# Filler transposes on TensorE at the seams of a six-stage decoder kernel, and a last group of tokens added and stored in smaller lots

## Chip, cores and metric

One NeuronCore of a Trainium2 chip. The metric is the device time of one execution in microseconds, lower is better.

## What is computed

Two pre-norm decoder layers on 64 sequences of 64 tokens, width 128 (4096 tokens, 32 tiles of 128 tokens). Each of six steps is `x = x + f(layernorm(x))`:

```
x = x + L0_attn(ln(x))     # complex diagonal state-space scan, 64 states, output weights
x = x + L0_xattn(ln(x), ctx, ctx)   # 16 heads of 8, softmax over the 64 context rows of the sequence
x = x + L0_ffn(ln(x))      # x + 2 shared experts + top 2 of 8 experts (128 -> 512 -> 128, exact gelu)
x = x + L1_attn(ln(x))     # retention, 8 heads, keys 64, values 128, rotary, decay, group norm, silu gate
x = x + L1_xattn(ln(x), ctx, ctx)   # as above, with projected queries, keys and values
x = x + L1_ffn(ln(x))      # top 2 of 8 experts with biases, tanh gelu
```

All in float32.

## The kernel before

Each step is one stage (a phase): state-space, attention 0, feed-forward 0, retention, attention 1, feed-forward 1. X stays in SBUF. A stage is one block in which every engine runs its own instruction list in order and waits on semaphores; at a stage's end all engines meet (line 110 in the profile's releasers), then the next begins. So a seam is the tail of one stage, where the last tiles run through a chain of engines, and the head of the next, where VectorE and GpSimd first make the row statistics (`RowStatistics`: mean and variance on VectorE, the power -1/2 on GpSimd in lots of tiles) before a normalised tile (`xn`) exists.

Inside a stage the tiles are software-pipelined by hand: `skewed` calls `step` with the part of tile s, s-1, s-2 and so on, each for another step of the computation; after the last tile, `depth` steps more drain the pipeline with fewer parts alive (`live`).

- `ssm_phase`: 8 groups of 4 tiles. TensorE's last step (s = N = 8) waits for `z_cos` (VectorE) and `z_sin` (GpSimd) of the last group, then does 12 products into `bank_o` (lines 521 to 523).
- `attention`: a tile's scores (line 894), softmax on VectorE and ScalarE, 8 transposes of the probabilities (920), ScalarE's copy of them (861), 16 products with v (909), VectorE's division (802), GpSimd's addition to X (769). LAG is 1 in attention 0 and 2 in attention 1. It has fillers at its head already: `warm` transposes the identity into an unused part of a PSUM bank, 32 times before the first tile, then 8, 8, 8, 6, 6.
- `ffn_phase`: at its head TensorE runs `warm(WARM_START)`, 16 fillers (line 1975), then for every tile a transpose of `xn` (1983), which ScalarE copies (1925), and the gate product (1987). VectorE makes the top-2 routing and the lists of rows from it. In feed-forward 0 (`ffn0`) TensorE does six units of the two shared experts meanwhile (`SharedExperts`, lines 1410 and 1423). Then 71 slot tiles of expert work follow: a gather by GpSimd's indirect DMA (1658), products (2056, 2067), a store of the results (1630), and at the end a gather of each token's two result rows (1671), which VectorE adds to X with the gate weights (`add_rows`, 1609), in groups of 4 tiles. In feed-forward 0 the remaining shared units stand behind the expert work. In feed-forward 1 (`ffn1`, `last`) SP stores X to the output in 8 lots of 4 tiles (1639). Its 80 fillers behind the routing's prefix product, and 2 and 24 more, are there already.
- `retention_phase`: tile parts on TensorE are, in order of a step: query and key projection (1243 to 1247), their transposes (1277), the output product of tile s-3 (1291, 8 products, two instruction records each), value projection, scores (1315), the transpose of the next `xn` (1322), the gate projections (1254 to 1256), the transposes of the normed tile (1342), the products with v (1352).

A float32 product shows as two records in the profile, a transpose as one.

## Time and profile before

| | us |
|---|---|
| median of 3 executions | 1178.07 |
| the three | 1187.37, 1178.07, 1177.08 |
| profiled execution | 1190.92 |
| its span | 1189.1 |
| TensorE busy in it | 1086.3 (91%) |
| VectorE busy in it | 792.0 (67%) |
| ScalarE busy in it | 648.1 (55%) |
| GpSimd busy in it | 565.2 (48%) |
| mean granted clock of TensorE, as a share of full | 0.954 |

The span runs from the first to the last instruction of the profiled execution; the time of an execution has some 2 us more around it. The profiled execution is not one of the three. The granted clock has two levels here, 0.50 (1.2 GHz) and 1.00 (2.4 GHz); a value in between is a window with a change in it.

### The profile page before, as it was taken

What the parts mean: (1) busy time and instruction counts of PE and PEld (TensorE: products, weight loads), DVE (VectorE), ACT (ScalarE), POOL (GpSimd) and SP (SyncE); (2) the same over time, 40 slices, a digit from 0 to 9 for tenths busy, and PEclk for the clock granted to TensorE, in tenths of its full rate; (3) what the DMA queues carried; (4) which work ended last, traced back from release to release, by engine and by line L of the source; (5) the groups of instructions that cost most, each with busy time, mean ns of one, the idle gap of its engine ahead of it and who ended that gap; (6) DMA issues with size and microseconds to landing.
All of it is one profiled execution on the core that took longest, in us unless ns stands there. A gap on an engine that the chain in (4) does not pass through costs nothing. (4 is left out here: it accounts for less than half of the span.)

```text
span 1189.1 us, 30833 instructions
## 1 busy us (share of the span) xinstructions
PE 1086.3 (91%) x11280; PEld 910.5 (77%) x11280; DVE 792.0 (67%) x1772; ACT 648.1 (55%) x1175; POOL 565.2 (48%) x540
## 2 busy tenths in 40 slices
PE   6979999999999999699999999998799987999980
PEld 4766666778999977578888888887567767899980
DVE  6776998562322343368888888887488977766772
ACT  4515777484566534155566666665378752466540
POOL 4762332205665576375433333333334440777775
PEclk9999999599999999899999999999899988999995
DMA  8005220201223231100000000000011015233442
GB/s 207 10 11 194 55 57 23 88 2 45 79 76 78 75 113 43 42 11 2 0 0 0 0 0 0 0 0 1 5 24 19 18 60 193 66 90 85 95 113 81
DMA packets 59533, 61.30 MB, mean 52 GB/s; under 512 B 12240, under 2 KB 48464, under 8 KB 58928
## 3 DMA queue, kind: packets, MB, share of 16 engines
q1 hardware_dynamic: 49904, 42.18, 12.0%
q0 software_dynamic: 8640, 17.71, 6.2%
q8 instruction: 58, 0.95, 0.3%
q14 instruction: 35, 0.29, 0.1%
q10 hardware_dynamic: 896, 0.17, 0.1%
HBM read 42.33 MB, written 15.60 MB: 49 GB/s over the span
## 5 line engine op out<-in xcount | busy, mean ns | idle before, releaser
L1658 POOL DMA_INDIRECT f_xn<-f_xn_rows,f_source x142 | 136.1, 958 | 142.5 <-DVE f_source L1822 79.0
L2056 PE MATMUL f_bank<-f_xT,f_w_tile 128*128 128x128 f32 x1136 | 151.2, 276 | 0.0
L1671 POOL DMA_INDIRECT f_rows<-f_slots_y,f_slots x128 | 123.2, 963 | 56.9 <-issue 37.5
L2067 PE MATMUL f_bank<-f_w_down,f_hidden 128*128 x1136 | 149.5, 275 | 0.0
L2056 PEld LDWEIGHTS f_bank<-f_xT,f_w_tile 128*128 128x128 f32 x1136 | 139.4, 193 | 0.0
L2067 PEld LDWEIGHTS f_bank<-f_w_down,f_hidden 128*128 128x128 f32 x1136 | 138.0, 192 | 0.0
L1079 POOL TENSOR_TENSOR ret_rstd<-ret_var,ret_minus_half 128x8 f32<-128x8 f32 x32 | 52.7, 1647 | 157.6 <-DVE ret_var L1119 157.2
L909 PEld LDWEIGHTS a_mixed_psum<-a_v_diag,a_probT 128*64 128x64 f32 x2048 | 65.8, 138 | 59.1 <-ACT a_probT L861 43.6
L769 POOL TENSOR_TENSOR X<-X,a_mixed 128x128 f32<-128x128 f32 x64 | 29.2, 456 | 154.7 <-DVE a_mixed L802 151.3
L810 DVE TENSOR_REDUCE a_top<-a_scores 128x16 f32<-128x1024 f32 x64 | 78.3, 1224 | 32.2 <-PE a_scores L894 30.9
L1952 ACT ACTIVATE f_w_tile<-f_w_up 128x512 f32 x142 | 87.6, 619 | 20.2 <-DVE f_owner L1847 18.4
L861 ACT ACTIVATE a_probT<-a_probT_psum 128x1024 f32<-128x1024 f32 x64 | 65.5, 1024 | 56.2 <-PE a_probT_psum L920 56.2
L1082 POOL TENSOR_TENSOR ret_qk<-ret_qk,ret_turned 128x1024 f32<-128x1024 f32 x32 | 76.4, 2388 | 31.5 <-DVE ret_turned L1141 31.5
L1896 DVE COPY f_y_out<-f_bank 128x128 f32<-128x128 f32 x71 | 20.6, 291 | 92.7 <-PE f_bank L2067 92.7
L813 DVE TENSOR_TENSOR a_prob<-a_scores,a_top 128x1024 f32<-128x1024 f32 x64 | 78.3, 1224 | 2.2
L909 PE MATMUL a_mixed_psum<-a_v_diag,a_probT 128*64 128x18 f32 x2048 | 71.3, 212 | 7.8 <-ACT a_probT L861 5.3
L1962 ACT ACTIVATE f_hidden<-f_before_gelu 128x512 f32<-128x512 f32 x71 | 44.9, 632 | 61.2 <-DVE f_before_gelu L1881 61.2
L1962 ACT ACTIVATE f_hidden<-f_bank 128x512 f32<-128x512 f32 x71 | 42.4, 597 | 58.7 <-PE f_bank L2056 58.7
L1291 PE MATMUL ret_ps<-ret_wo,ret_gated 128*128 128x128 f32 x512 | 68.6, 290 | 4.9 <-DVE ret_gated L1111 4.8
L920 PE MATMUL a_probT_psum<-ident,a_prob 128*128 128x128 f32 x512 | 69.9, 280 | 2.9 <-ACT a_prob L835 2.9
L1204 ACT ACTIVATE ret_v<-ret_ps 128x512 f32<-128x512 f32 x64 | 38.3, 598 | 58.0 <-PE ret_ps L1247 57.5
L1291 PEld LDWEIGHTS ret_ps<-ret_wo,ret_gated 128*128 128x128 f32 x512 | 62.8, 200 | 8.5 <-DVE ret_gated L1111 7.0
(290 smaller groups left out, 2699.4 us busy)
## 6 DMA issues: line engine op xcount, KB each, us to landing
f_slots_y<-f_y_out SPq DMA_DIRECT2D x70, 128.0 KB, 1.9
a_v_rows<-in_ctx SPq DMA_DIRECT2D x16, 256.0 KB, 4.0
f_xn_rows<-f_xn SPq DMA_DIRECT2D x16, 256.0 KB, 6.6
f_w_up<-in_f_up SPq DMA_DIRECT2D x1, 2560.0 KB, 8.9
f_w_down<-in_f_down SPq DMA_DIRECT2D x1, 2560.0 KB, 15.4
f_xn<-f_xn_rows,f_source POOLq DMA_INDIRECT x142, 2.6
X<-in_x SPq DMA_DIRECT2D x4, 512.0 KB, 6.3
kv_ctxT<-in_ctxT SPq DMA_DIRECT2D x8, 256.0 KB, 5.7
```

The lines of the kernel that those rows point to most:

```text
L810: dve.tensor_reduce(top[b][:], bank_s[b][:], AXIS.X, ALU.max).then_inc(S["top_ready"], 1)
L813: dve.tensor_tensor(prob[b][:], bank_s[b][:], top[b][:].unsqueeze(2).to_broadcast([P, HEADS, SEQ]), ALU.subtract)\
L909: last = pe.matmul(bank_o[64 * row:64 * row + 64, 18 * hp:18 * hp + 18], probT[b][:, hp, 64 * row:64 * row + 64], v_diag[octet][:, 2 * (tu ...
L920: last = pe.transpose(bank_t[:, hp, :], prob[b][:, 2 * hp:2 * hp + 2, :].rearrange("p h t -> p (h t)"), g.ident[:])
L1082: pool.tensor_tensor(qk[k % 2][:], qk[k % 2][:], turned[k % 2][:], ALU.add)\
L1291: last = pe.matmul(ps_vg[:, 0:D], gated[b][:, h, :], wo[:, h, :], start=(h == 0), stop=(h == H - 1))
L1658: pool.indirect_dma_start(out=x_in[:, s % RING, :], out_offset=None, in_=xn_rows[:, :], in_offset=bass.IndirectOffsetOnAxis(ap=source[:, s ...
L1671: pool.indirect_dma_start(out=rows[m % len(rows)][:, t, n, :], out_offset=None, in_=slots_y[0:whole[part] * P, :], in_offset=bass.Indirect ...
L1952: nc.scalar.activation(w_tile[s % W_RING][:].unsqueeze(1), w_up[:, bass.ds(expert + E0, 1), :], ACT.Copy)\
L1962: nc.scalar.activation(hidden[m % 3][:].rearrange("p j t -> p (j t)"), before_gelu[m % 3][:].rearrange("p j t -> p (j t)") if biased else ...
L2056: last = pe.matmul(bank_h[m % 3][:, j * P:(j + 1) * P], w_tile[m % W_RING][:, j * P:(j + 1) * P], xT[m % 3][:], start=True, stop=True)
L2067: last = pe.matmul(bank_y[m % 2][:, 0:D].unsqueeze(1), hidden[m % 3][:, j, :], w_down[:, bass.ds(expert + E0, 1), j, :], start=(j == 0), s ...
```

## The change

- State-space: 20 transposes of the identity ahead of the last wait for z (s == N).
- Attention, both: 8 and 14 fillers in the last two drain steps, after the place of the scores and before the product with v; 14 more behind the last step.
- Feed-forward, both: WARM_START from 16 to 28. In feed-forward 0, 20 fillers behind the last shared unit.
- Retention: 24 fillers at the head of TensorE's list; 10 and 20 ahead of the waits of the last two output products; 12 ahead of the wait of the last normed transposes.
- Feed-forward 1, the last group of 4 tiles: each tile's two gathers count on a semaphore of their own (3 more are made), VectorE adds a tile as soon as its two rows have landed (`add_last_rows`), and SP stores the last 4 tiles as two lots of 2 (`OUT_LOTS`). SP's last waits for the expert result stores (`stores_done`) stay in feed-forward 0 only.

```diff
--- before.py
+++ after.py
@@ -70,7 +70,7 @@
         self.stored = ctx.enter_context(nc.semaphore("stored"))
         self.phase_ctx, self.phase_sems = None, []
         self.landed = [[ctx.enter_context(nc.semaphore(f"rows_landed{k}")), 0] for k in range(24)]
-        self.gathered = [[ctx.enter_context(nc.semaphore(f"rows_gathered{k}")), 0] for k in range(8)]
+        self.gathered = [[ctx.enter_context(nc.semaphore(f"rows_gathered{k}")), 0] for k in range(8 + GROUP - 1)]
         self.X = self.sbuf("X", [P, TILES, D])
         self.stats = self.sbuf("stats", [P, TILES, 6])
         self.mean = self.sbuf("mean", [P, TILES])
@@ -512,6 +512,9 @@
                     m = s - 1
                     if m >= 0:
+                        if s == N:
+                            for _ in range(20):
+                                pe.transpose(bank_t[:, 0:P], g.ident[:], g.ident[:])
                         pe.wait_ge(S["z_cos_ready"], m + 1)
                         pe.wait_ge(S["z_sin_ready"], m + 1)
                         need(pe, S["x_updated"], m)
@@ -725,7 +728,7 @@
         LAG = 2 if projected else 1
         N, UNROLL = TILES, 2 * OTILES
-        WARM = (32, 8, 8, 8, 6, 6)
+        WARM, WARM_LAST, WARM_END = (32, 8, 8, 8, 6, 6), (8, 14), 14
         SHIFTED_AT = UNROLL - 3
         def warm(pe, count):
@@ -896,6 +899,8 @@
                                                  k_diag[octet][dims, :, 2 * (turn % OTILES) + row, :],
                                                  start=True, stop=True)
                         last.then_inc(S["scores_in_psum"], 1)
+                    if not live(s - LAG, N) and s > LAG:
+                        warm(pe, WARM_LAST[s - LAG - N])
                     m, b, turn = s - LAG - 2, (k - LAG) % 2, k - LAG - 2
                     if live(m, N):
                         octet = (turn // OTILES) % 2
@@ -922,6 +927,7 @@
                                                 g.ident[:])
                         last.then_inc(S["probT_in_psum"], 1)
                 skewed(pe, N, LAG + 2, step, UNROLL)
+                warm(pe, WARM_END)
 R_HEADS, R_KEY, R_VAL = 8, 64, 128
@@ -1256,6 +1262,12 @@
                         last = pe.matmul(out, wg_high[:, cols], x_low[which][:], start=False, stop=True)
                     return last
+                def warm(bank, count):
+                    for _ in range(count):
+                        pe.transpose(bank[:, 0:P], g.ident[:], g.ident[:])
+
+                warm(ps_t, 24)
+
                 def step(i, k):
                     ahead, even = UNROLL * i + k, k % 2
@@ -1283,6 +1295,8 @@
                     if live(m, N):
                         if isinstance(m, int) and m == 0:
                             pe.wait_ge(S["loaded"], 16 * 6)
+                        if isinstance(m, int) and m >= N - 2:
+                            warm(ps_qk, 10 * (m - N + 3))
                         pe.wait_ge(S["gated_ready"], m + 1)
                         pe.wait_ge(S["gate_ready"], m + 2 if live(s, N) else min(m + 2, N))
                         if not live(s, N):
@@ -1330,6 +1344,8 @@
                             last = gates(b, ((k - 1) // 2) % 2, part)
                         last.then_inc(S["gate_in_psum"], 1)
                     m, b = s - 2, (k - 2) % 4
+                    if isinstance(m, int) and m == N - 1:
+                        warm(ps_qk, 12)
                     if live(m, N):
                         pe.wait_ge(S["normed_ready"], m + 1)
                         if live(s - 1, N):
@@ -1444,6 +1460,9 @@
         x = self.g.X[:, GTILES * n:GTILES * (n + 1), :]
         dve.tensor_tensor(x, self.bank_y[n % 2][:].rearrange("p (t d) -> p t d", d=D), x, ALU.add)\
             .then_inc(self.y_added, 1)
+
+
+OUT_LOTS = [(GTILES * m, GTILES * (m + 1)) for m in range(GROUPS - 1)] + [(TILES - GTILES, TILES - 2), (TILES - 2, TILES)]
 def ffn_phase(g, name, spec):
@@ -1559,7 +1578,7 @@
         stored = [g.sem(f"{name}_y_stored{k}") for k in range(Y_RING)]
         added = [g.sem(f"{name}_added{n}") for n in range(TOP_K)]
         landed, landed_base = g.transfer_sems(g.landed, [size for _, size in lots])
-        gathered, gathered_base = g.transfer_sems(g.gathered, [TOP_K * GTILES] * GROUPS)
+        gathered, gathered_base = g.transfer_sems(g.gathered, [TOP_K * GTILES] * (GROUPS - 1) + [TOP_K] * GTILES)
         bc = lambda ap: ap[:].unsqueeze(2).to_broadcast(by_token)
         per_token = lambda ap: ap[:].unsqueeze(1).to_broadcast(by_token)
@@ -1597,8 +1616,12 @@
             n, half = quarter // 2, quarter % 2
+            if quarter == 0 and m == GROUPS - 1:
+                for k in range(GTILES):
+                    dve.wait_ge(gathered[m + k], gathered_base[m + k] + 16 * TOP_K)
+            elif quarter == 0:
+                dve.wait_ge(gathered[m], gathered_base[m] + 16 * TOP_K * GTILES)
             if quarter == 0:
-                dve.wait_ge(gathered[m], gathered_base[m] + 16 * TOP_K * GTILES)
                 if shared:
                     dve.wait_ge(shared.y_added, m + 1)
             elif quarter == 2:
@@ -1608,6 +1631,20 @@
                 x = g.X[:, tile, :]
                 dve.scalar_tensor_tensor(out=x, in0=rows[m % len(rows)][:, t, n, :], scalar=pair[:, n, tile:tile + 1], in1=x,
                                          op0=ALU.mult, op1=ALU.add).then_inc(added[n], 1)
+
+        def add_last_rows(dve):
+
+
+            m = GROUPS - 1
+            for t in range(GTILES):
+                tile = GTILES * m + t
+                x = g.X[:, tile, :]
+                dve.wait_ge(gathered[m + t], gathered_base[m + t] + 16 * TOP_K)
+                for n in range(TOP_K):
+                    if n:
+                        dve.wait_ge(added[0], tile + 1)
+                    dve.scalar_tensor_tensor(out=x, in0=rows[m % len(rows)][:, t, n, :], scalar=pair[:, n, tile:tile + 1],
+                                             in1=x, op0=ALU.mult, op1=ALU.add).then_inc(added[n], 1)
         def stores_done(eng, upto):
@@ -1634,12 +1671,13 @@
                     following.sync(sp)
                 sp.wait_ge(S["rows_stored"], 16 * GROUPS)
                 if spec["last"]:
-                    for m in range(GROUPS):
-                        sp.wait_ge(added[1], GTILES * (m + 1))
-                        sp.dma_start(g.out.rearrange("(i p) d -> p i d", p=P)[:, GTILES * m:GTILES * (m + 1), :],
-                                     g.X[:, GTILES * m:GTILES * (m + 1), :]).then_inc(g.stored, 16)
-                    sp.wait_ge(g.stored, 16 * GROUPS)
-                stores_done(sp, len(stores))
+                    for begin, end in OUT_LOTS:
+                        sp.wait_ge(added[1], end)
+                        sp.dma_start(g.out.rearrange("(i p) d -> p i d", p=P)[:, begin:end, :], g.X[:, begin:end, :])\
+                            .then_inc(g.stored, 16)
+                    sp.wait_ge(g.stored, 16 * len(OUT_LOTS))
+                else:
+                    stores_done(sp, len(stores))
             @block.gpsimd
             def _(pool):
@@ -1671,7 +1709,7 @@
                             pool.indirect_dma_start(
                                 out=rows[m % len(rows)][:, t, n, :], out_offset=None, in_=slots_y[0:whole[part] * P, :],
                                 in_offset=bass.IndirectOffsetOnAxis(ap=slots[:, n, tile:tile + 1], axis=0))\
-                                .then_inc(gathered[m], 16)
+                                .then_inc(gathered[m + t if m == GROUPS - 1 else m], 16)
             @block.vector
             def _(dve):
@@ -1910,7 +1948,9 @@
                         following.low(dve)
                     if shared and m >= FIRST_UNITS // 2:
                         add_shared(m)
-                    if m >= len(ADDED_AT):
+                    if m == GROUPS - 1 and spec["last"]:
+                        add_last_rows(dve)
+                    elif m >= len(ADDED_AT):
                         for quarter in range(4):
                             add_rows(dve, m, quarter)
                     if not spec["last"]:
@@ -2072,9 +2112,11 @@
                         collect(front + HOT_LATER.index(s - 1))
                 if shared:
                     shared.tensor(pe, FIRST_UNITS, 2 * GROUPS)
-
-
-WARM_START, WARM_COUNT, WARM_BETWEEN, WARM_UP = 16, 80, 2, 24
+                    for _ in range(20):
+                        pe.transpose(bank[0][:, 0:P], g.ident[:], g.ident[:])
+
+
+WARM_START, WARM_COUNT, WARM_BETWEEN, WARM_UP = 28, 80, 2, 24
 def ffn0(g, weights, held):
```

## Rows read from the trace of the kernel before

**Rows 1.** Page of the profile: span, and the granted clock in 40 slices
```profile
span 1189.1 us, 30833 instructions
...
PEclk9999999599999999899999999999899988999995
```

**Rows 2.** Windows of 1 us, attention 0 head: busy us of each engine, PEclk, DMA
```profile
86.00:87.00 1.00, 0.00 (x0) 0.00 (x0) 0.00 (x0) 0.00 (x0) 0.35 (x1) 0.56 0.00 0
...
93.00:94.00 1.00, 0.81 (x8) 0.57 (x6) 0.00 (x0) 0.15 (x1) 1.00 (x1) 1.00 1.05 451
```

**Rows 3.** Timeline, state-space tail and attention 0 head: start, us, engine, line, [idle before]
```profile
81.11 0.46 PE L521 MATMUL ssm_bank<-ssm_w_cos,ssm_z_cos 128*128 128x128 f32 x2 [2.74 <-POOL ssm_z_sin L456]
...
87.24 6.46 PE L734 MATMUL a_xT_psum<-ident 128*128 128x128 f32 x32 [3.22 <-PEq L110]
...
90.38 0.49 ACT L854 ACTIVATE a_xn<-X,a_shift,rstd 128x128 f32<-128x128 f32 x1 [13.88 <-DVE a_shift L786]
```

**Rows 4.** Timeline, attention 1 head, weight loads of the 32 fillers already there
```profile
844.43 3.48 PEld L734 LDWEIGHTS a_xT_psum<-ident 128*128 128x128 f32 x32 [1.57 <-issue]
```

**Rows 5.** Timeline, attention 0 tail and feed-forward 0 head
```profile
208.27 1.11 PE L909 MATMUL a_mixed_psum<-a_v_diag,a_probT 128*64 128x18 f32 x32 [1.11 <-ACT a_probT L861]
...
211.50 2.80 PE L1975 MATMUL f_bank<-ident 128*128 128x128 f32 x16 [2.12 <-PEq L110]
...
214.43 8.47 DVE L1694 TENSOR_SCALAR f_xn<-X,mean,rstd 128x128 f32<-128x128 f32 x32 [1.83 <-POOL rstd L159]
```

**Rows 6.** Timeline, feed-forward 0, first shared units
```profile
232.50 8.99 PE L1410 MATMUL f_bank<-f_xnT,f_w_up 128*128 128x512 f32 x16
...
245.81 3.60 PE L1410 MATMUL f_bank<-f_xnT,f_w_up 128*128 128x512 f32 x8
```

**Rows 7.** Windows of 10 us, feed-forward 0 head
```profile
220.00:230.00 10.00, 10.00 (x58) 10.00 (x58) 3.10 (x14) 5.13 (x19) 0.00 (x0) 0.50 0.33 120
```

**Rows 8.** Timeline, feed-forward 1 head
```profile
971.97 3.27 PEld L1975 LDWEIGHTS f_bank<-ident 128*128 128x128 f32 x16 [2.31 <-issue]
...
977.17 8.83 ACT L1925 ACTIVATE f_xnT<-f_bank 128x128 f32<-128x128 f32 x29 [0.54 <-PE f_bank L1983]
```

**Rows 9.** Timeline, feed-forward 1, end of the gate stage
```profile
992.16 0.43 DVE L1720 TENSOR_TENSOR f_both<-f_chosen 128x256 f16<-128x256 f32 x1
992.65 0.10 PEld L1995 LDWEIGHTS f_bank<-f_both,f_before 128*128 128x128 f16 x1 [6.31 <-DMA f_b_down<-in_L_ffn_b]
```

**Rows 10.** Timeline, retention head
```profile
494.36 0.21 DVE L141 TENSOR_TENSOR mean<-stats 128x32 f32<-128x32 f32 x1 [0.74 <-PEq L110]
...
498.07 0.47 PE L1322 MATMUL ret_ps<-ident,ret_xn 128*128 128x128 f32 x1 [8.58 <-ACT ret_xn L1222]
...
499.24 0.79 PE L1243 MATMUL ret_ps<-ret_wqk_high,ret_x_high 128*128 128x512 f32 x1 [0.69 <-DVE ret_x_low L1167]
...
502.28 1.23 DVE L1130 TENSOR_TENSOR ret_qk<-ret_ps,ret_cos 128x1024 f32<-128x1024 f32 x1 [3.10 <-PE ret_ps L1247]
```

**Rows 11.** Timeline, retention tail
```profile
821.20 2.05 PE L1291 MATMUL ret_ps<-ret_wo,ret_gated 128*128 128x128 f32 x16
...
831.54 1.64 POOL L1079 TENSOR_TENSOR ret_rstd<-ret_var,ret_minus_half 128x8 f32<-128x8 f32 x1 [7.34 <-DVE ret_var L1119]
...
834.10 1.21 DVE L1148 TENSOR_TENSOR ret_normed<-ret_ps,ret_rstd 128x1024 f32<-128x1024 f32 x1
...
839.37 3.78 PE L1291 MATMUL ret_ps<-ret_wo,ret_gated 128*128 128x128 f32 x16 [2.91 <-DVE ret_gated L1111]
```

**Rows 12.** Chain that ended last, its last pieces: start, us, what
```profile
1177.87 2.44 DMA f_rows<-f_slots_y,f_slots
```

**Rows 13.** Groups of instructions by line and form, 1176 to 1190 us
```profile
L1609 DVE SCALAR_TENSOR_TENSOR X<-f_rows,f_weights,X 128x128 f32<-128x128 f32 x8 | 2.3, 348 | 7.6 <-DMA f_rows<-f_slots_y,f_slots 7.6
```

**Rows 14.** DMA issues by line, whole span: KB each, median us from issue to landing
```profile
f_slots_y<-f_y_out SPq DMA_DIRECT2D x70, 128.0 KB, 1.9
...
out<-X SPq DMA_DIRECT2D x8, 256.0 KB, 3.1
```

## The prediction

> **What bounds the kernel now.** I read the page first: the granted clock of TensorE is full nearly everywhere, and the PEclk line dips in a few slices only [rows 1]. So more TensorE speed can be had only in those dips, and the next view is the windows of 1 us around each of them. They lie at the seams between stages, where TensorE has run out of work: at the attention 0 head the clock stands at 0.56 on the way down in 86 to 87 us and is full again at 93 us [rows 2]. In between TensorE did nothing but filler transposes (32 of them from 87.24) [rows 3]. Third, the timeline of each seam: which engine is late there, and what the TensorE work costs at 1.2 and at 2.4 GHz. Last, the chain at the very end, which is indirect transfers, additions on VectorE and the store, with no TensorE in it [rows 12 to 14].
>
> The **times** have to be read with it. The three are 1187.37, 1178.07 and 1177.08, the profiled execution took 1190.92, with a span of 1189.1 and 1.8 outside. So the profiled execution lies 12.9 above the median. In it the feed-forward 0 head is the dearest dip by far: 10 us at clock 0.50 in one window [rows 7]. I work out below that this dip costs 9.0 us, which is close to the 9.3 between the slow one of the three times and the median. I take it that the two times near 1178 don't have this dip, and so make two sums: one against the profiled execution, one against the median.
>
> **Prices.** A filler transpose costs 3.48 / 32 = 0.109 us at full clock [rows 4] and 3.27 / 16 = 0.204 at half [rows 8].
>
> **State-space tail, 20 fillers.** They go before the wait for the last z products, where TensorE idles 2.74 us until 81.11 [rows 3]. 20 x 0.109 = 2.2, so they end 0.5 early: cost 0, and 0.5 less cover than before. The clock doesn't fall in that gap but in the next, the 3.22 us of idle before 87.24 [rows 3], where nothing is added. If the clock held there, the 32 fillers would take 3.5 instead of 6.46, and end near 90.9, when the first normalised tile is ready (90.38 + 0.49) rather than at 93.7: a gain of 2.8. As this gap is left open I take 0 of it; bounds 0 and 2.8.
>
> **Attention tails, 8 + 14 + 14 fillers, twice.** The last product with v waits 1.11 us for ScalarE's copy [rows 5]. The 14 in front of it need 1.53; counted from the last transposed block's issue, some 0.2 before the idle starts, they end 0.2 late. Cost 0.2 each, 0.4 for both attentions (bounds 0 and 0.42 each, the second being 1.53 - 1.11). The 8 take 0.87 in a gap of the same kind; the last 14 take 1.53 of the 2.12 before the next stage's TensorE starts at 211.50 [rows 5]. So the long gap shrinks to about 0.6, and I expect the clock to hold through both seams.
>
> **Feed-forward 0 head, 28 fillers for 16, with the clock now held.** At full clock 28 take 3.05, from 211.50 to 214.55, and the first normalised tile comes at 214.43 + 0.35 = 214.8 [rows 5]: hidden. The 32 tiles of transpose and gate product then run at half clock now: 19 ScalarE copies in 10 us, 0.53 a tile [rows 7]. The same loop in feed-forward 1, at full clock, does 29 in 8.83, 0.305 a tile [rows 8]. 32 x (0.53 - 0.305) = 7.2. Behind it the first 16 shared products take 8.99 where 8 take 3.60 at full clock: 8.99 - 7.20 = 1.8 [rows 6]. TensorE works without a gap there until the gathered tiles arrive, and VectorE's list waits for the gate results, so all of it is on the path: 9.0. This is gained in an execution that has the dip, and is 0 in one that hasn't.
>
> **Feed-forward 1 head.** The same 28, now at full clock, end at 975.0 against 975.6. The loop gains about 5 tiles x 0.22 = 1.1 us. But the gate stage ends on two things together: the one-hot sum, 992.16 + 0.43 = 992.6, and the weight transfer that landed just before (TensorE's idle is put down to it) [rows 9]. VectorE comes 1.1 earlier, the transfer doesn't: gain 0.5, bounds 0 and 1.1. The clock falls again in that wait, before and after.
>
> **Feed-forward 0 tail and retention head, 20 + 24.** The 20 run in an idle of some 5 us: free. The 24 start with the stage (VectorE's first instruction there is at 494.36), 3.7 us before the first normalised tile is transposed at 498.07 [rows 10]. At full clock they take 2.6 (free), at half 4.9 (1.2 late). The work they should help is the first projection: it starts at 499.24, and VectorE gets it at 502.28 [rows 10], 3.0 us at half clock, 1.5 at full. So between -1.5 and +1.2; the next projection, at half clock too, may gain or lose the same. I take -0.8, since the 24 leave too small a gap to drop the clock once it is up; bounds -3.0 and +1.5.
>
> **Retention tail, 10 + 12 + 20.** The last two output products take 3.7 and 3.78 us at half clock; at full clock 2.05 [rows 11]. The last one is bare on the path (X, its statistics and the next stage wait for it): 1.7. The one before is followed by VectorE's addition and then the normalisation at 834.10, which also needs GpSimd's power, done at 831.54 + 1.64 = 833.18 [rows 11]: gain 0.9, not 1.6, what is late next being GpSimd. The fillers fit: 20 x 0.109 = 2.2 in the 2.91 before the last product [rows 11]. Sum 2.6, bounds 1.0 and 3.3.
>
> **The end.** The last pair of gathered rows lands at 1180.3 [rows 12]. Then 8 multiply-adds take 2.3 [rows 13]; after the change 6 of them are done by then and two in series are left, about 0.9 with the wait between: 1.4. The store moves 128 KB instead of 256: 3.1 against 1.9 for the nearest transfer of that size [rows 14], which goes another way, so 0.5 of the 1.2. Three more semaphores cost nothing that a row shows. Four waits for long landed stores go from SP's end: 0, bounds 0 and 0.4. GpSimd's 1.25 us a gather stays. Gain 1.9, bounds 1.4 and 3.0.
>
> **Sum.** -2.6 (retention tail) - 1.9 (end) - 0.8 (retention head) - 0.5 (feed-forward 1 head) + 0.4 (attention tails) = -5.4. Against the median 1178.07 that is **1172.7**, taken as 1172.5. Against the profiled execution 9.0 more is gained: 1190.92 - 14.4 = 1176.5, and I expect the three times after to lie together, without one near 1187.
>
> **Rivals.**
> *The dip was in all executions* and the median differs from the profile for another cause. Then the 9.0 come on top: 1163.5. For it: the profile shows the dip. Against: the 9.3 between the times. Chance 0.11.
> *Open seams close too* (attention 0 head 2.8, second retention projection 1.5): 1168. Against: nothing is added in those gaps. Chance 0.14.
> *Fillers hold back real work.* They run at half clock where the clock wasn't held: 24 at the retention head 1.2 late, 28 at a feed-forward head 28 x 0.204 = 5.7 instead of 3.3, so 2.4 late: 1172.7 + 2.0 + 2.4 = 1177. For it: the long idle before the retention head. Chance 0.15.
> *Transposes don't raise the clock.* In the attention 0 head they did: 32 fillers and nothing else, and full clock at 93 us [rows 2, 3]. If they didn't, only the end gains (1.9), the 24 and the 28 come late (1.2 + 2 x 2.4), and the time is 1178.1 - 1.9 + 6.0 = 1182. Chance 0.03. The Trainium skill has this rule, in "TensorE: Matmul & The Clock Gate", part 4 on the PE-mode transpose: transposes don't count as busy in the same way, and full clock doesn't engage for them. By that rule this change could not work; the trace disagrees.
> *Slower.* The fillers shift the seams so that the loop at the feed-forward 0 head runs at half clock as in the profile (+9.0), also in the executions that hold now, with the late fillers (+3.6): 1178 - 2 + 12.6 = 1189. It decides if the clock falls while the 28 fillers run and isn't back when the loop starts. Against: in feed-forward 1 the 16 fillers and five tiles behind them, begun at half clock, were enough to bring it back [rows 8]. Chance 0.05.
>
> **How the numbers follow.** The forecast has 0.52. The range, 1162 to 1181, takes in the first three rivals and leaves out the last two. 1% of the time, 11.8 us, is about what a measurement of this kernel can tell from no change. Below 1166.3 lie the first rival and a part of the second: 0.19. Above 1189.9 lies the upper part of the last: 0.03. The rest, 0.78, is within 1%.
>
> **What the profile would show.** Clock 1.00 at the feed-forward 0 and 1 heads, with about 0.3 us a tile; both last output products of retention near 2 us, the normalisation before it waiting for GpSimd; two multiply-adds behind the last gather; the projection after the retention head's fillers reaching VectorE 3.4 to 4.2 us after its tile is transposed. The last product with v 0.2 later. I am wrong if the median executions before had other dips than the profiled one, which the three times can't show, or if the gap of 0.5 us at a seam still drops the clock.

## Result and profile after

| | before | after |
|---|---|---|
| median of 20 executions, us | 1188.28 | 1176.62 |
| lowest and highest | 1177.08, 1203.88 | 1173.93, 1188.54 |
| profiled execution | 1190.92 | 1175.59 |
| its span | 1189.1 | 1173.8 |
| mean granted clock in it | 0.954 | 0.978 |

The ratio of after to before is 0.9934, 95% interval 0.9908 to 0.9961; it leaves out executions over 1.5% above the kernel's fastest, the medians don't. The 1176.62 lies within the range, and 4.1 above the forecast of 1172.5. Yet the median moved by 11.7 and not by 5.4, since that of before isn't 1178.07: over 20 executions it is 1188.28.

The page of after, the windows of [rows 2] and [rows 7] in it, and one at its retention head:

```profile
span 1173.8 us, 31237 instructions
...
PEclk9999999999999999999999999999999998999995
```
```profile
93.00:94.00 1.00, 1.00 (x12) 0.47 (x5) 0.33 (x1) 0.98 (x2) 1.00 (x1) 1.00 1.14 492
...
220.00:230.00 10.00, 10.00 (x46) 6.04 (x47) 7.09 (x20) 8.71 (x22) 0.00 (x0) 1.00 0.16 58
...
489.00:490.00 1.00, 1.00 (x4) 0.80 (x3) 0.00 (x0) 0.00 (x0) 1.00 (x1) 0.50 0.16 21
```

One dip is left in the page ahead of the end, in feed-forward 1; the others of [rows 1] are gone. Shorter falls, too short for a digit of the page, are left: one is at the retention head, where the clock is at half from 488.1 to 491.5 (third line). Each stage begins with GpSimd's constant for the row statistics. These are the five in after, the first of attention 0, the last of feed-forward 1:

```profile
86.89 0.12 POOL L154 MEMSET minus_half<- 128x32 f32 x1 [0.85 <-POOLq L110]
209.14 0.12 POOL L154 MEMSET minus_half<- 128x32 f32 x1 [1.10 <-POOLq L110]
483.00 0.12 POOL L154 MEMSET minus_half<- 128x32 f32 x1
828.63 0.13 POOL L154 MEMSET minus_half<- 128x32 f32 x1 [8.69 <-POOLq L110]
956.58 0.12 POOL L154 MEMSET minus_half<- 128x32 f32 x1 [1.08 <-POOLq L110]
```

From the same instruction in the other profiles come the stage times, us. The last three rows are further profiles of the two kernels, taken with the experiments:

| profile | span | state-space | attention 0 | feed-forward 0 | retention | attention 1 | feed-forward 1 |
|---|---|---|---|---|---|---|---|
| before | 1189.1 | 87.2 | 124.3 | 282.9 | 350.1 | 127.5 | 217.1 |
| after | 1173.8 | 86.9 | 122.2 | 273.9 | 345.6 | 128.0 | 217.2 |
| before, third | 1189.1 | 86.8 | 123.0 | 273.8 | 347.6 | 133.9 | 224.0 |
| before, fifth | 1178.5 | 88.4 | 121.7 | 273.8 | 347.8 | 129.3 | 217.6 |
| after, second | 1182.3 | 86.7 | 123.7 | 281.3 | 345.6 | 128.1 | 216.9 |

The first pair has 9.0 from feed-forward 0, as in the prediction, 4.4 from retention (3.4 forecast) and 2.0 from attention 0 (none forecast). The third and fifth say that it is one draw. Before and third have the same span and not the same dips.

Feed-forward 0 head (answers to [rows 5 to 7]): ScalarE's copies in the gate loop, 8.83 / 29 = 0.304 us a tile, and the first 16 shared products, 7.11 against 8.99.

```profile
213.87 8.83 ACT L1965 ACTIVATE f_xnT<-f_bank 128x128 f32<-128x128 f32 x29 [0.19 <-PE f_bank L2023]
...
223.00 7.11 PE L1426 MATMUL f_bank<-f_xnT,f_w_up 128*128 128x512 f32 x16
```

Retention tail (answers to [rows 11]): the last two output products at 2.05 each, and VectorE's normalisation (second fence) still waiting for GpSimd between them. In the second line the 12 fillers, in the fourth the 20:

```profile
816.94 2.05 PE L1305 MATMUL ret_ps<-ret_wo,ret_gated 128*128 128x128 f32 x16 [0.63 <-DVE ret_gated L1117]
818.83 1.47 PE L1267 MATMUL ret_ps<-ident 128*128 128x128 f32 x12
...
822.18 2.35 PE L1267 MATMUL ret_ps<-ident 128*128 128x128 f32 x20
825.25 2.05 PE L1305 MATMUL ret_ps<-ret_wo,ret_gated 128*128 128x128 f32 x16 [0.73 <-DVE ret_gated L1117]
```
```profile
819.97 1.22 DVE L1154 TENSOR_TENSOR ret_normed<-ret_ps,ret_rstd 128x1024 f32<-128x1024 f32 x1 [0.65 <-POOL ret_rstd L1085]
```

The end (answers to [rows 12 to 14]), the timeline from the last gather on:

```profile
1162.58 0.94 POOL L1709 DMA_INDIRECT f_rows<-f_slots_y,f_slots  x1 [0.30 <-issue]
...
1165.05 0.74 DVE L1646 SCALAR_TENSOR_TENSOR X<-f_rows,f_weights,X 128x128 f32<-128x128 f32 x2 [1.67 <-DMA f_rows<-f_slots_y,f_slots]
```

VectorE is done 0.74 us after the last landing instead of 2.31. But from the start of the last gather to the end of the span it is 1173.8 - 1162.58 = 11.22 us, and before 1189.1 - 1177.87 = 11.23. The shorter chain gained nothing. The list of SP's waits, before and after (us in total, times, longest), says that SP then stood idle for somebody:

```profile
SPq L1618 <- PEq L1618: 3.0, 1, 3.0
SPq L1618 <- DMA out<-X: 1.8, 1, 1.8
```
```profile
SPq L1655 <- PEq L1655: 5.1, 1, 5.1
SPq L1655 <- DMA out<-X: 1.4, 1, 1.4
```

The engine named had been done for long: TensorE's last product began at 1138 and nothing of TensorE stands behind it. What comes last at the block's close is a drain step on GpSimd (an instruction at the close of every block, left out there in run 3), behind its gathers. It is no row of its own in the views; the trace's records have it end 9.1 us behind the end of the last gather's instruction in both kernels, and in feed-forward 0 too. The output store had landed 7.1 us behind the start of the last gather before, and lands 5.0 behind it after.

### The profile page after: what moved, and what is told of

It reads as the page before. It is cut to its first block and busy times, and to the rows that moved or that the text cites. A ratio compares the mean times of both kernels' runs of the same rounds, so it can differ in the third digit from the quotient of the medians.

```text
span 1173.8 us, 31237 instructions
## 1 busy us (share of the span) xinstructions
PE 1089.1 (93%) x11482; PEld 914.9 (78%) x11482; DVE 793.3 (68%) x1772; ACT 647.7 (55%) x1175; POOL 565.1 (48%) x540
## 5 line engine op out<-in xcount | busy, mean ns | idle before, releaser
L838 ACT ACTIVATE a_prob<-a_prob 128x1024 f32<-128x1024 f32 x64 | 67.1, 1049 | 2.9 <-DVE a_prob L816 2.9
L1305 PE MATMUL ret_ps<-ret_wo,ret_gated 128*128 128x128 f32 x512 | 65.3, 281 | 1.5 <-DVE ret_gated L1117 1.4
## 6 DMA issues: line engine op xcount, KB each, us to landing
f_slots_y<-f_y_out SPq DMA_DIRECT2D x70, 128.0 KB, 1.8
```

The lines of the kernel that those rows point to most:

```text
L838: nc.scalar.activation(prob[b][:], prob[b][:], ACT.Exp, scale=1.0 / math.sqrt(HEAD))\
```

## Experiments

Sixteen runs in four sets (1 to 4, 5 to 8, 9 to 12, 13 to 16), each set on another chip; the kernel before ran beside each. In what follows the **upper group** of its executions are those at a mean clock of 0.960 or more, the **lower** those at 0.958 or less. Over all four sets, 91 executions (one record of 5859.63 us is left out): 42 in the upper, median 1178.4, and 49 in the lower, median 1191.4. The share differs from set to set (14 of 34, 10 of 23, 15 of 23, 10 of 11), so the ratio of a set leans on it, and I read stage times and groups beside it.

**1. Attention tails and feed-forward heads alone.**

```
-        WARM = (32, 8, 8, 8, 6, 6)
+        WARM, WARM_LAST, WARM_END = (32, 8, 8, 8, 6, 6), (8, 14), 14
+                    if not live(s - LAG, N) and s > LAG:
+                        warm(pe, WARM_LAST[s - LAG - N])
+                warm(pe, WARM_END)
-WARM_START, ... = 16, ...
+WARM_START, ... = 28, ...
```

> The kernel before with two edits alone: the 8, 14 and 14 fillers in both attention tails, and 28 fillers for 16 at both feed-forward heads. Theory: most executions of the kernel before run the feed-forward 0 head at half clock, and these fillers take that away. Then feed-forward 0, from stage start to stage start, falls from 282.9 us in the profile of before to 273.9 as in that of the kernel after, the other stages stay within 0.5, and the median is some 8 to 9 us below that of before, a ratio of 0.992 to 0.993. Rival: the 11.7 us between the medians come from the retention and state-space edits and from which executions were drawn; then the ratio is within 0.002 of 1.000.

Measured: median 1181.82 (1178.04 to 1186.33), clock 0.964 to 0.970, ratio 1.0002 (0.9966 to 1.0038). Feed-forward 0 took 275.6. Both theories half right: by the ratio nothing is gained, yet none of 12 executions is in the lower group, where 14 of 34 of before are. In that set the median of before was 1181.05 (1180.6 without the record of 5859.63), and no longer 1188.28: my 0.992 rested on "most executions". These fillers take the tail of slow executions away and leave the rest above before's upper group (1181.8 against 1178.4; the profile has 349.3 in retention and 124.8 in attention 0). The mean of all executions is 1182.5 against 1184.7.

**2. After without them.** The reverse of the edit above, on the kernel after.

> The kernel after without those two edits (no fillers in the attention tails, 16 at the feed-forward heads), all else as after. Theory: feed-forward 0 goes back from 273.9 to about 283 us and the median comes out 8 to 9 us above that of the kernel after, near 1185; against before a ratio of 0.997. Rival: the state-space and retention fillers are what moved the median; then this kernel stays within 2 us of 1176.6.

Measured: median 1178.88 (1174.26 to 1199.14), ratio 0.9986 (0.9940 to 1.0032); feed-forward 0 took 275.5 in the profile. Four executions lie at 1174 to 1175, two at 1197 and 1199 with clock 0.952. Neither theory holds: the expected 283 wasn't there, and the median is 2.3 above that of the kernel after, not 8 and not within 2. The clock did fall at the seam (3.4 us of half clock from 209.8), but it came back: the long dip isn't a fixed consequence of the missing fillers, and the profile drew an execution without it.

**3. Without GpSimd's drain.**

```
-        with self.nc.Block() as block:
+        with self.nc.Block(no_gpsimd_drain=True) as block:
...
-        with nc.Block() as block:
+        with nc.Block(no_gpsimd_drain=spec["last"]) as block:
```

The first edit stands in a helper that closes a block behind every stage; those drains take 0.04 us each.

> The kernel after, with the last stage's block and the block behind it closed without GpSimd's drain step. Theory: the end of the program is set by that step on GpSimd, which lies behind its last gather; from the start of the last gather to the end of the span it is 11.23 us before and 11.22 after. Without it the end is set by the output store, which lands near 1167.3 in the profile of after: the span ends some 5 us earlier, 6.0 to 6.5 us behind the last gather's start instead of 11.2, and the median is near 1171.5. Rival: it is set by TensorE's queue, as the profile's waits name it, or by the additions and the store; then nothing changes beyond 0.5 us.

Measured: last gather to end of span 6.2 us, feed-forward 1 took 212.0; median 1175.94 (1170.94 to 1181.29), ratio 0.9956 (0.9924 to 0.9988). The theory holds to the tenth in the profile. SP's waits now have the store last:

```profile
SPq L1655 <- DMA out<-X: 1.5, 1, 1.5
SPq L1655 <- PEq L1655: 0.2, 1, 0.2
```

The median fell less than 5 against that of the kernel after, as seven of the 12 executions have a clock under 0.976 and lie 4 to 9 us above the middle of the other five (1172.2). The means fell by 2.7 from run 4 to this one, and by 3.0 from run 7 to run 8 below, so the 5.0 is what the profiles show and not what all executions gained. What the drain guards against no run here shows.

**4. The old end, all fillers.** The additions, semaphores, output lots and last waits as before the change.

> The kernel after with the last group's additions, gather semaphores, output lots and last waits of the kernel before; all fillers stay. Theory of the GpSimd step: from the start of the last gather to the end of the span it stays 11.2 us, and the median stays within 0.5 us of 1176.6. Rival (additions and store set the end): 1.5 to 1.9 us more in both.

Measured: last gather to end 11.2, feed-forward 1 took 217.0, median 1177.76 (1173.93 to 1184.40), ratio 0.9964 (0.9929 to 0.9999). VectorE's eight additions take 2.31 again and SP's wait at the close is back at 2.9, and the end is where it was:

```profile
1163.36 2.31 DVE L1628 SCALAR_TENSOR_TENSOR X<-f_rows,f_weights,X 128x128 f32<-128x128 f32 x8 [7.65 <-DMA f_rows<-f_slots_y,f_slots]
```
```profile
SPq L1651 <- PEq L1651: 2.9, 1, 2.9
SPq L1651 <- DMA out<-X: 1.8, 1, 1.8
```

With the third run this is shown: the change at the end is worth nothing as long as the drain is there. The old end without the drain was not run; by the landings of the store, 7.1 and 5.0 behind the last gather, I estimate that the change is worth 2 us there.

**5, 9, 10, 13, 14. The kernel before, again.**

> The kernel before, unchanged, for a second profile. In 34 executions measured beside the first four experiments 20 lie at a mean clock of 0.960 to 0.968 with a median of 1178.4 us, and 14 at 0.946 to 0.956 with 1191.7. Theory: what parts the two groups is the feed-forward 0 head. If this execution is of the first group (about 6 in 10), feed-forward 0 takes 274 to 276 us instead of the 282.9 of the first profile, and the other stages differ by less than 1 us each. Rival: another seam parts them, and feed-forward 0 takes 283 us here too.

> The kernel before, unchanged, for a third profile; both profiles so far are of the group at a mean clock under 0.957, with 283 to 284 us in feed-forward 0. Theory: an execution of the other group (0.960 to 0.968, about half of them) has 274 to 276 us there and a time near 1178.4, and against it the kernel after gains only what its retention stage gains, about 2 us. Rival: in the other group feed-forward 0 takes 283 us too and another stage is shorter.

> As the third profile of the kernel before, the same kernel once more, since each profile falls in either group with about even chance. Theory and rival as there.

> The kernel before, unchanged, once more. Theory: if the execution is of the upper group, all stages are at the least that the four profiles show, 85.9 + 121.8 + 273.8 + 347.6 + 127.5 + 217.0 = 1173.6 us of span, with 1 to 3 us more for single short falls of the clock; no stretch of half clock over 11 us before the end. Rival: the upper group also has a long stretch of half clock, in a place that the four profiles don't show.

> The kernel before, unchanged, a sixth time, since each profile falls in either group with about even chance. Theory and rival as for the fifth.

Measured: 1187.27, 1190.90, 1192.93, 1180.36 and 1192.93 us. The second has its dip in feed-forward 0 (283.7) like the first. The third doesn't (273.8): it has 34 us of half clock at the feed-forward 1 head, 224.0 there, and 14 us in attention 1, 133.9. The fourth and the sixth have both feed-forward heads (279.9 and 223.8, 279.9 and 224.2), and in feed-forward 0 the long dip starts inside the gate loop: in the fourth the clock is down from 211.5, back at 214.9 and down again from 218.3 for 13.7 us (windows of 4 us, the last number but two the clock):

```profile
214.00:218.00 4.00, 3.90 (x33) 3.63 (x34) 3.91 (x16) 3.03 (x12) 4.00 (x3) 0.89 0.78 241
218.00:222.00 4.00, 4.00 (x26) 4.00 (x26) 4.00 (x16) 2.31 (x9) 0.71 (x5) 0.54 0.68 250
```

So the theory that feed-forward 0 alone parts the groups falls; there are three places. Windows of 10 us of the third (us, busy times of PE, PEld, DVE, ACT, POOL, PEclk, DMA), with feed-forward 1 begun at 965.1:

```profile
220.00:230.00 10.00, 10.00 (x52) 6.58 (x51) 7.13 (x22) 8.62 (x24) 0.00 (x0) 1.00 0.23 87
```
```profile
970.00:980.00 10.00, 10.00 (x58) 10.00 (x58) 6.44 (x25) 5.07 (x19) 3.19 (x6) 0.50 1.04 399
980.00:990.00 10.00, 6.29 (x35) 6.19 (x35) 3.25 (x8) 3.38 (x12) 0.00 (x0) 0.50 0.79 289
```

19 copies in 10 us, as in [rows 7], in the other feed-forward stage. The fifth is of the upper group, and as the theory says it has no stretch of half clock over 11 us ahead of the end; its span is 1178.5 where I had 1173.6 and 1 to 3 more, by single falls (state-space 88.4, attention 1 129.3):

```profile
220.00:230.00 10.00, 10.00 (x53) 6.64 (x53) 7.13 (x22) 8.62 (x23) 0.00 (x0) 1.00 0.22 80
...
970.00:980.00 10.00, 4.92 (x47) 4.78 (x46) 6.90 (x21) 4.47 (x16) 0.00 (x0) 0.88 0.94 361
```

**6. The kernel after, again.**

> The kernel after, unchanged, for a second profile. Some third of its executions lie at a mean clock of 0.964 to 0.974 and 1179 to 1188 us. If this is one of those, its stage times and granted clock show which seam still falls to half clock in it; theory: the attention 0 head, where a gap before the fillers was left open (2.8 us). If it is of the main group, stages repeat the first profile within 0.5 us. Rival: the slower executions have the half clock inside a stage, in another place than a seam.

Measured: 1184.15 us, feed-forward 0 took 281.3. The rival holds, a place inside a stage and not a seam: the fillers carried full clock through the seam, and it fell in the gate loop at 216.9, with TensorE at work without a gap before:

```profile
216.58 0.31 PE L2023 MATMUL f_bank<-ident,f_xn 128*128 128x128 f32 x1
216.72 0.29 PE L2027 MATMUL f_bank<-f_gate_w,f_xnT 128*128 128x8 f32 x2
216.86 0.41 PE L2023 MATMUL f_bank<-ident,f_xn 128*128 128x128 f32 x1
217.07 0.44 PE L2027 MATMUL f_bank<-f_gate_w,f_xnT 128*128 128x8 f32 x2
217.36 0.45 PE L2023 MATMUL f_bank<-ident,f_xn 128*128 128x128 f32 x1
```

So the fillers make the long dip rarer and don't exclude it. Of the 45 executions of kernels with all fillers and no edit in this loop that keep the drain (after, this one, 4 and 7) 7 lie more than 5 us above 1176.4 (the median of those 18 of after's 20 executions that lie under 1181); of the kernel before, measured beside the same runs, 37 of 77 lie more than 5 above 1178.4. Runs 3 and 8, without the drain, have 8 of 24 more than 5 above 1171.4, so with them it is 15 of 69.

What the fillers do with certainty stands in the clock records of all 18 profiles, the two of before and after and the sixteen of the runs: in how many of them the clock is down within 3 us of the seam, or in the tail of retention.

| place | profiles without fillers there | with them |
|---|---|---|
| attention 0 to feed-forward 0 | 9 of 9 | 0 of 9 |
| attention 1 to feed-forward 1 | 9 of 9 | 0 of 9 |
| retention tail | 8 of 8 | 0 of 10 |

At the two seams TensorE idles 2.12 to 2.24 us without the fillers, and its 16 fillers behind the gap take 2.80 to 3.65 us; with them it idles 0.63 to 0.77, and the 28 take 3.25 in all nine profiles, at both seams. In after:

```profile
209.18 3.25 PE L2015 MATMUL f_bank<-ident 128*128 128x128 f32 x28 [0.63 <-PEq L110]
...
956.62 3.25 PE L2015 MATMUL f_bank<-ident 128*128 128x128 f32 x28 [0.68 <-PEq L110]
```

How long the clock then stays down is what differs between executions: at the feed-forward 0 seam 3.4 us in seven of the nine profiles and 23.9 and 27.3 in two, at the feed-forward 1 seam 6.8 to 10.2 in five and 34.1 in four. The long dips that are left with closed seams start later, inside the gate loop: here 6.6 us after the stage's start, and in run 16 7.3 us after that of feed-forward 1. Why the clock falls or stays down there in one execution and not in another stays open.

**7 and 8. Fillers in feed-forward 1's wait for its biases**, without and with the edit of 3:

```
+                if not shared:
+                    warm(50)
                 wait_for_weights(pe)
```

> The kernel after with 50 more fillers on TensorE behind the gate products of feed-forward 1, in the 6.2 us in which it waits for the expert biases. Theory: the clock falls in that wait, so the 80 fillers behind the prefix products take 11.5 us instead of 8.7 and the first product with the one-hot tiles starts 0.86 us after its input is ready; with the clock held it starts on time, the first gather comes 0.9 us earlier, and feed-forward 1 takes 216.3 us instead of 217.2. Rival: the first gather waits for VectorE alone; then nothing changes (217.2), and the 50 fillers at worst delay the prefix products by up to 0.5.

> The kernel after with both the 50 fillers and the last stage closed without GpSimd's drain step. Theory: 5.0 us from the end and 0.9 from the first gather, feed-forward 1 at 211.3 us, median near 1170.7 where after is at 1176.6; faster than both kernels. Rival: only the 5.0, median 1171.6.

Measured: 1177.33 (1174.69 to 1183.81), ratio 0.9981 (0.9948 to 1.0014), and 1171.95 (1169.69 to 1185.26), ratio 0.9940 (0.9898 to 0.9981). Feed-forward 1 took 217.1 and 212.1. The first half of the theory holds, the 80 fillers now take 8.9; the gain doesn't come, since the prefix products start 0.8 us later than in after (21.0 us after the stage's start against 20.2). In run 8:

```profile
976.34 0.43 DVE L1758 TENSOR_TENSOR f_both<-f_chosen 128x256 f16<-128x256 f32 x1
...
977.71 0.61 PE L2035 MATMUL f_bank<-f_both,f_before 128*128 128x256 f16 x1 [1.57 <-DMA f_b_down<-in_L_ffn_b]
...
978.60 8.91 PE L2015 MATMUL f_bank<-ident 128*128 128x128 f32 x80
```

The second row names what they wait for: VectorE's input (`f_both`, first row) is there at 976.77, the bias transfer isn't. In run 8 it lands 15.9 us after its issue, in run 12, with the same 50 fillers, after 14.8; there the products start 20.25 us after the stage's start and the first gather comes at 34.89 instead of the 35.52 of after. From profile to profile the transfer's last part lands 19.4 to 21.0 us after the stage's start (run 7 at 21.0, the fifth profile of before, which has no such fillers, at 20.6). So what stands between these fillers and their gain is a late transfer; that the fillers delay it no run shows. In run 7 the 50 fillers themselves also last until then, as the clock fell among them (7.11 us).

**11, 12 and 16. Fillers in feed-forward 0's gate loop**: one a tile in the kernel before, one a tile and one in two tiles in the kernel after without the drain (12 has the 50 of run 8 as well).

```
                         .then_inc(S["logits_in_psum"], 1)
+                        if shared:
+                            warm(1)
```

> The kernel before with one more filler per tile in the loop of transposes and gate products of feed-forward 0, nothing else. Theory: the loop itself is too light to keep or regain full clock in some executions (in the second profile of after the clock fell at 216.9 us, 3 us into the loop, with TensorE without a gap since 210.4). With a filler in each tile the clock comes back within the first tiles after the seam's gap and stays: no execution of 12 with 283 us in feed-forward 0, none at a mean clock under 0.957, against 36 of 77 before; the loop takes 0.30 to 0.40 us a tile, so feed-forward 0 takes 274 to 279 us and the times lie together at 1178 to 1182. Rival: the gap at the seam decides, not the loop; then about half of the executions still lie above 1187, with 3.5 to 6.5 us more in the loop (a filler costs 0.109 at full and 0.204 at half clock).

> The kernel after closed without GpSimd's drain step, with the 50 fillers behind the gate products of feed-forward 1, and with one filler per tile in the gate loop of feed-forward 0. Theory: no execution loses the clock in that loop (4 of 12 did without the loop's fillers, at 1181 to 1185), at the price of up to 3.5 us in all: 1172 to 1175 with a spread of less than 4 us. Rival: the loop's fillers hide in its waits, and the median stays at 1171.7 to 1172; or they don't keep the clock, and a fifth to a third of the executions still lie 10 us higher.

> The kernel after, closed without GpSimd's drain step, with a filler in every second tile of the gate loop of feed-forward 0 (16 in all). With one in every tile no execution of 12 was over 1180, and feed-forward 0 took 276.6 us instead of 273.9. Theory: the price halves, 275.3 us, and the clock is still held: a main time of 1173 with none of 12 over 1180. Rival: 16 fillers aren't enough or the number of such executions is chance; then 2 to 4 of 12 lie at 1181 to 1185 as in the two kernels without loop fillers.

Measured: 1188.19 (1181.49 to 1200.23), ratio 1.0039 (0.9994 to 1.0085); 1174.37 (1171.66 to 1179.75), ratio 0.9920 (0.9885 to 0.9955); 1174.15 (1172.23 to 1179.03, 6 executions), ratio 0.9837 (0.9791 to 0.9882) in the set where before had 10 of 11 in the lower group. Run 11 can't part its theories: the profile has feed-forward 0 at 276.6 with 3.4 us of half clock only, but feed-forward 1 at 223.8, and 8 of 12 executions are at a clock of 0.957 or less, by one place or another. In run 12 none of 12 is over 1180, in run 16 none of 6, as the theories say, but run 12's spread is 8.1 us and not under 4; and where 5 of 24 are over 1180 without the loop's fillers (runs 3 and 8), none of 18 could still be chance, about 1 in 20; 29 copies take 11.33 us in run 12 where they took 8.83:

```profile
215.37 11.33 ACT L1965 ACTIVATE f_xnT<-f_bank 128x128 f32<-128x128 f32 x29 [0.30 <-PE f_bank L2023]
```

The price of 2.7 us for one filler a tile (276.6 against 273.9; 275.0 with one in two tiles) is about what the rarer dip gives back: the means of runs 3, 8, 12 and 16 are 1175.4, 1175.1, 1175.3 and 1175.0, where after has 1177.7. And run 16's own profile, 1177.2 us long, shows 24 us of half clock at the feed-forward 1 head (216.9 against 212.0 in run 3), from 7.3 us after the stage's start, so the loop there isn't closed by 28 fillers either.

**15. Retention edits alone**, with the 20 fillers at the end of feed-forward 0.

```
+                warm(ps_t, 24)
+                        if isinstance(m, int) and m >= N - 2:
+                            warm(ps_qk, 10 * (m - N + 3))
+                    if isinstance(m, int) and m == N - 1:
+                        warm(ps_qk, 12)
```

> The kernel before with the retention edits alone: 24 fillers at its head, 10, 12 and 20 in its tail, and the 20 at the end of feed-forward 0. Theory: the retention stage takes 345.6 us as in the kernel after, against 347.6 to 350.1 in the four profiles of before; the feed-forward and attention heads keep their dips, so about half of the executions stay near 1189 and the rest go to 1176, 2.0 to 2.5 under the 1178.3 of before. Rival: the retention stage needs the other seams' fillers too; then it stays at 347.6 or more.

Measured: retention 345.2 us; the six executions at 1173.8, 1175.1, 1175.4, 1182.6, 1185.9 and 1197.5; ratio 0.988 (0.982 to 0.994). Three lie 3 to 5 us under the 1178.4 of before's upper group, which is more than the 2.0 to 2.5 of the theory, and the others are late as before. The ratio leans on a set in which before had 10 of 11 executions in the lower group. So the retention stage needs no other seam's fillers.

**The best version** is the kernel after without the drain, with or without the 50 fillers: 1171.95 and 1175.94 in the medians where the kernel after has 1176.62, the end 5.0 us earlier in the profiles; the means are 1175.1 and 1175.4 against 1177.7.

## Why the prediction was wrong, step by step

**The base of the forecast failed.** The step was "I take it that the two times near 1178 don't have this dip, and so make two sums", with the median of three as the base. Its first half is right: the fifth profile of before is such an execution, 273.8 in feed-forward 0. But an execution with a long dip is no exception to be set aside. It is 49 of 91, and so the median of before lies on the edge between two groups, 1179.5 in one set, 1181.05, 1187.64, 1188.28 and 1195.80 in others. I had the dip in all executions (0.11) or in none that set the median, and not the case in between. And it isn't one dip: the feed-forward 1 head (7 us) and attention 1 (up to 6) have it too.

**The sum against the profiled execution came out near, 1176.5 against 1175.6 in the profile of after and 1176.6 in its median, partly by errors that cancel.** Of the 15.3 us between the two spans 9.0 are in feed-forward 0, 4.4 in retention, 2.0 in attention 0 and 0.3 in state-space, less 0.4 in attention 1 and 0.1 in feed-forward 1. Its terms:

- *Feed-forward 0 head, -9.0.* 282.9 to 273.9, with 0.304 us a tile (0.305 worked out). Of the products' 1.8, 1.88 (8.99 to 7.11). Right for a pair of executions with and without the dip. "Held" was too strong: the second profile of after has 17 us of half clock there.
- *Retention tail, -2.6.* The last product 1.7 (3.78 to 2.05), as said. The one before gained 0.9 against the first profile (from one product's start to the next 9.19 to 8.31), limited by GpSimd as said; but in the third and fifth profiles it was at 2.05 already, and the gap 8.31. So 1.7 in those.
- *Retention head, -0.8.* The projection reached VectorE 3.77 us after its tile was transposed (4.21 before), within the 3.4 to 4.2. But "too small a gap to drop the clock once it is up" failed: in after it fell at 488.1, inside that first projection, for 3.4 us, behind a gap of 0.92. The stage as a whole fell by 4.4, so the head by some 1.8, within the bounds; against 347.8 of the upper group the whole stage gained 2.2, where I had 3.4.
- *The end, -1.9.* **Zero.** This step failed: it took the chain of gather, additions and store as what ends the program. VectorE's part shortened by 1.6 and the store by 0.5, near what was worked out, and GpSimd's drain ended the program in both kernels. The 8.8 us from the last landing to the span's end, against 2.3 of additions and 2.3 to 3.1 of store, left 3.4 to 4.2 unexplained; that was in the profile before.
- *Feed-forward 1 head, -0.5.* The prefix products came 0.5 earlier, but not for the reason given. The gate loop ended 0.5 earlier and not 1.1 (29 copies in 8.83 before already), and VectorE's sum was the last input in both profiles: 0.4 us behind the transfer before, with it (within 0.1) after. Then the 0.5 was lost in the 80 fillers behind them, 11.50 us instead of 10.79, as the clock fell in the wait and came back later: the first gather is at 35.52 after the stage's start, before at 35.39.

```profile
976.82 0.61 PE L2035 MATMUL f_bank<-f_both,f_before 128*128 128x256 f16 x1 [6.24 <-DMA f_b_down<-in_L_ffn_b]
...
977.70 11.50 PE L2015 MATMUL f_bank<-ident 128*128 128x128 f32 x80
989.04 0.68 PE L2049 MATMUL f_bank<-f_hot_tile,f_rows 128*128 128x32 f16 x8
```

- *Attention tails, +0.4.* The 14 took 1.69, not 1.53, and the last product with v came 0.40 behind ScalarE's copy instead of 0.06, in both attentions: 0.34 each and 0.7 in all, within the bounds. The gap ahead of the seam is 0.63, as said, and in none of nine profiles was the clock down there.
- *State-space tail and attention 0 head, 0.* In the first profile of after the open gap of 3.23 held, the 32 fillers took 3.69 and attention 0 gained 2.0; in six of the eight other profiles with the tail's 20 fillers attention 0 took 123.2 to 123.8, and the later ones of before have 121.7 to 123.2 without them. Part of a rival, by luck.

Against the upper group alone (1178.4 to 1176.4, a gain of 2.0) the terms that are real come near: 2.2 from retention less 0.7 at the attention tails is 1.5. The forecast had 5.4. The rest of the 11.7 between the medians goes with the share of late executions, 37 of 77 before and 7 of 45 with all fillers.

*Rivals.* Transposes do raise and hold the clock here: the 32 at the attention 0 head of before brought it back, from 0.56 in 86 to 87 us to 1.00 at 93, with nothing else on TensorE [rows 2, 3], and with fillers both seams into the feed-forward stages stay at full clock in 9 of 9 profiles. The rule of the Trainium skill, "TensorE: Matmul & The Clock Gate", part 4, is that full clock doesn't engage for transposes, which don't count as busy in the same way. These traces disagree. *Fillers hold back real work* is true for 0.34 at each attention tail; no other term of it shows.

## To carry to other kernels

Look at how the times of a kernel are spread before taking their median as a base: three times 10 us apart in two groups say that the median is one draw, and what a change does to the share of each group is then worth more than its sum. At the end of a program, account for every microsecond from the last data to the last instruction, on every engine; a shorter chain gains nothing if another engine's closing step is later. A filler pays where a wait is certain and a product behind it is bare on the path (1.7 us here). At the seams into a light stretch fillers closed the fall that came every time, and the long dips inside the stretch became rarer and did not go.

## What the runs showed of the hardware

- GpSimd's drain at a block's close ends 9.1 us behind the end of its last indirect DMA instruction, in feed-forward 0 and 1 of both kernels, though in feed-forward 1 the last rows had landed 2.4 us after that instruction's start; without it the end of the span came 6.2 us behind the start of the last gather instead of 11.2.
- Once down at half in or ahead of a loop of a transpose and an 8-column product a tile, the clock stayed there for 14 to 34 us in one execution and came back after 3.4 us in another of the same kernel. Between two executions the time follows the mean clock: 1173.9 us at 0.978, 1180.95 at 0.972, 1188.54 at 0.964 in the kernel after.
- The fall can come with TensorE at work without a gap (216.9 us in the second profile of after), so closed gaps alone don't guarantee full clock. At the two seams into the feed-forward stages the clock was down in 9 of 9 profiles where TensorE idled 2.12 to 2.24 us, and in none of 9 where it idled 0.63 to 0.77.
